# Three tile tables, slot arithmetic on GpSimd and bias columns by ScalarE in a macaron block (FFN, attention, FFN)

**Trace summary.** The page is one execution under the profiler, slowest core; times in us unless marked ns, Lnnn a source line. Parts: engine busy times, 40 slices in busy tenths (PEclk is TensorE's granted clock), DMA queues, the critical chain, the costliest instruction groups (busy, mean ns, idle before and its releaser), DMA issues.

```text
span 478.2 us, 14075 instructions
## 1 busy us (share of the span) xinstructions
PE 427.5 (89%) x4140; PEld 318.0 (66%) x4140; DVE 382.0 (80%) x1055; ACT 349.1 (73%) x782; POOL 349.1 (73%) x561
## 2 busy tenths in 40 slices
PE   7999999989878898999989998998888979899993
PEld 4347999767764565665656665565455559789993
DVE  4786788897888788988889889988888557687772
ACT  4416776777747998989989898888677947467771
POOL 8019898978857988698683974399766807798995
PEclk9899999999999999999999999999999999899998
DMA  7872434251100000000000000000011123223310
GB/s 205 252 290 57 95 86 152 64 178 42 29 25 18 14 15 14 13 8 14 10 14 2 3 3 3 2 13 14 21 36 37 36 54 80 74 71 96 77 33 13
DMA packets 28651, 27.03 MB, mean 57 GB/s; under 512 B 5685, under 2 KB 25948, under 8 KB 28019
## 3 DMA queue, kind: packets, MB, share of 16 engines
q1 hardware_dynamic: 24034, 17.65, 12.4%
q0 software_dynamic: 4544, 8.49, 6.6%
HBM read 16.56 MB, written 12.71 MB: 61 GB/s over the span
## 4 chain that ended last, share of the span: by engine, by line
PE 41%; DVE 23%; issue 12%; POOL 12%; ACT 7%; DMA 2%; DVEq 1%; ACTq 0%; POOLq 0%
DVE Smax L1769 8%; PE PS L862 8%; PE PS L878 8%; PE PS L1005 5%; PE PS L958 5%; PE PS L981 4%; POOL out L632 3%; PE PS L940 3%; POOL Unread L603 2%; DVE St L1388 2%; DMA Pt<-rows,TokI 2%; ACT Pt L1231 2%; PE PS L924 2%; PE PS L917 1%; PE PS L1035 1%
## 5 line engine op out<-in xcount | busy, mean ns | idle before, releaser
L1769 DVE TENSOR_REDUCE Smax<-PS 128x4 f32<-128x1024 f32 x128 | 155.8, 1224 | 30.8 <-PE PS L958 30.0
L1231 ACT ACTIVATE Pt<-PS 128x1024 f32<-128x1024 f32 x128 | 126.4, 1024 | 18.4 <-PE PS L981 15.1
L878 PE MATMUL PS<-W,HsT 128*128 x624 | 85.2, 280 | 3.7 <-DVE Ys L1640 3.6
L862 PE MATMUL PS<-XsT,Ws 128*128 128x128 f32 x624 | 84.0, 278 | 1.0 <-ACT XsT L1135 0.7
L878 PEld LDWEIGHTS PS<-W,HsT 128*128 128x128 f32 x624 | 76.8, 194 | 6.7 <-issue 5.7
L862 PEld LDWEIGHTS PS<-XsT,Ws 128*128 128x128 f32 x624 | 77.3, 194 | 4.5 <-ACT XsT L1135 1.9
L1005 PE MATMUL PS<-Pt,Vg 128*32 128x256 f32 x1024 | 68.5, 385 | 0.4
L705 POOL TENSOR_TENSOR HL<-Rn,Zero 128x512 fp32r<-128x512 f32 x28 | 35.3, 1283 | 38.1 <-DVE Rn L1752 36.6
L610 POOL DMA_INDIRECT Pt<-rows,TokI x39 | 40.3, 1034 | 29.9 <-DVE TokI L1586 19.4
L603 POOL MEMSET Unread<- 128x352 f32 (+1 forms) x140 | 62.0, 443 | 0.2
L958 PE MATMUL PS<-QkT 24*128 24x256 f32 x512 | 59.7, 306 | 2.0 <-DVE Smax L1769 1.7
(11 more groups left out here) (255 smaller groups left out, 725.2 us busy)
## 6 DMA issues: line engine op xcount, KB each, us to landing
AtCol<-slots SPq DMA_DIRECT2D x39, 65.5 KB, 1.9
rows<-XX SPq DMA_DIRECT2D x8, 288.0 KB, 4.3
XX<-x SPq DMA_DIRECT2D x8, 256.0 KB, 4.2
W<-w1T SPq DMA_DIRECT2D x2, 1024.0 KB, 6.2
W<-w2T SPq DMA_DIRECT2D x2, 1024.0 KB, 9.1
mid<-mid_second SPq DMA_DIRECT2D x1, 1472.0 KB
mid<-Ys SPq DMA_DIRECT2D x16, 64.0 KB
QkT<-NmaxT SPq DMA_DIRECT2D x64, 4.0 KB
```

The lines of the kernel that those rows point to most:

```text
L862: last = nc.tensor.matmul(PS[:, h_bank(n) + c // 2, (c % 2) * P:(c % 2 + 1) * P], Ws[:, n % R_WS, c * P:(c + 1) * P], XsT[:, n % 2, :], st ...
L878: last = nc.tensor.matmul(PS[:, y_bank(n), 0:P], HsT[:, n % 2, c, :], W2[:, ds(e * D_FF + c * P, P)], start=(c == 0), stop=(c == FC - 1))
L1231: nc.scalar.activation(Pt[:, m % 2, 2 * pair:2 * pair + 2, :, :].rearrange("p h c t -> p (h c t)"), PS[:, score_bank(m, pair):score_bank(m ...
L1769: nc.vector.tensor_reduce(Smax[:, b % 2, :, at:at + 33:32].rearrange("p t h -> p h t"), PS[:, max_bank(m, pair):max_bank(m, pair) + 2, :]. ...
```

**Starting point.**

| | before |
|---|---|
| median of 3 runs | 482.72 us (481.8 to 483.8) |
| the profiled execution | 479.99 us, span 478.2 us |
| PE busy | 427.5 us (89%) |
| DVE busy | 382.0 us (80%) |
| ACT busy | 349.1 us (73%) |
| POOL busy | 349.1 us (73%) |
| chain that ended last | PE 41%, DVE 23%, issue 12%, POOL 12%, ACT 7% |
| 300 to 340 us | PE 35.77, DVE 34.31, ACT 33.47, POOL 29.50 us busy |
| 370 to 400 us | PE 25.88, DVE 18.33, ACT 20.77, POOL 14.05 us busy |
| 420 to 478 us | PE 50.34, DVE 39.54, ACT 34.83, POOL 48.65 us busy |
| granted TensorE clock | 1.00 from 130 to 400 us, 0.91 from 400 to 420, 0.98 after |

**Task.**

```python
x = x + 0.5 * ffn(layernorm(x))       # first expert stage
x = x + attn(layernorm(x))            # q, k, v, rms norm of q and k, rope, softmax(scores + 1), @ wproj.T
x = x + 0.5 * ffn(layernorm(x))       # second expert stage

def ffn(x):                           # x: 4096 x 128
    logits = x @ Wr.T + br            # 8 experts
    expert_idx = argmax(logits)       # first of equal ones
    h = relu(W1[e] @ x + b1[e])       # for the token's expert e
    return W2[e] @ h + b2[e]
```

**Change tried.**

- A third table. The expert and slot tables of the second stage now come in three parts: tiles 0 to 12 from lots 0 and 1 (step 58), tiles 13 to 18 from lots 0 to 2 (`more_tiles` in step 63, `more_table` in the first tiles), tiles 19 to 38 as before. SyncE fetches each part once the lots it needs are stored.
- The slot arithmetic of each lot (`lot_slots`) is done by GpSimd, with the sum over 8 experts as three halvings; norm and logits of the third lot move from VectorE to GpSimd too, the logits in step 58.
- VectorE makes the running counts of a lot with one scan in place of eight, and the parts of the one-hot choice are spread over several steps. It copies the first three W1 blocks and bias columns of the second stage (`weights`, step 61); from then on ScalarE copies the bias columns.
- The last lot's norm and logits stand on GpSimd ahead of scatter 0 (before: ahead of scatters 3 and 4); its stores stand behind scatter 3 (before: 8), with the pause of 352 columns (before: 480). GpSimd drains in step 29 and ahead of that norm.
- TensorE turns the first two tiles and multiplies the first inside step 64; two groups of filler products go.

```diff
-POOL_NORM_AT = {32: 0, 45: 1}
-POOL_LOGITS_AT = {35: 0, 48: 1}
-NORM_AT = {56: 2}
-INVERSE_AT = {34: 0, 47: 1, 57: 2}
-LOGITS_AT = {57: 2}
-HOT_AT = {37: 0, 49: 1, 57: 2}
-PICK_AT = {38: 0, 50: 1, 57: 2}
-SEEN_AT = {38: 0, 50: 1, 57: 2}
-RANK_AT = {41: 0, 53: 1, 59: 2}
-PLACE_AT = {42: 0, 54: 1, 59: 2}
-STORE_AT = {43 + j: (j,) for j in range(12)} | {55: (12, 13), 56: (14, 15), 57: (16,), 58: (17, 18), 59: (19,),
-                                                60: (20, 21), 61: (22, 23), 62: (24, 25)}
-TABLE_AT = 60
+POOL_NORM_AT = {32: 0, 44: 1, 57: 2}
+INVERSE_AT = {34: 0, 46: 1, 58: 2}
+POOL_LOGITS_AT = {35: 0, 46: 1, 58: 2}
+LARGEST_AT = {38: 0, 50: 1, 59: 2}
+TIES_AT = {39: 0, 51: 1, 59: 2}
+PICK_AT = {42: 0, 51: 1, 59: 2}
+SEEN_AT = {46: 0, 54: 1, 59: 2}
+RANK_AT = {47: 0, 55: 1, 61: 2}
+POOL_SLOT_AT = {47: 0, 55: 1, 61: 2}
+DRAIN_AT, WEIGHTS_AT = 29, 61
+STORE_AT = {48: (0,), 49: (1,), 50: (2,), 51: (3, 4), 52: (5, 6), 53: (7, 8), 54: (9, 10), 55: (11,),
+            56: (12, 13), 57: (14, 15), 58: (16, 17), 59: (18, 19),
+            62: (20, 21), 63: (22, 23, 24), 64: (25,)}
+TABLE_AT, SCALE_AT, MORE_AT = 58, 62, 63
+FIRST_FULL = ROUTE_LOTS[1][1] - N_EXP + 1
 FULL = ROUTE_LOTS[LAST_LOT - 1][1] - N_EXP + 1
 TAIL = 65
 FIRST_ROWS = 3
 PAUSE = 352
 LONG_PAUSE = 480
-STORES_BEHIND = 8
+STORES_BEHIND = 3
 LATE_LOADS = 3
-DRAIN_FIRST = {1: (65,)}
-DRAIN_SECOND = {2: (66, 67), 3: (68,)}
-FILL_TURN, FILL_MAXIMA, FILL_END = {50: 5}, {58: 6}, 9
+TABLES = {FIRST_FULL: 3, FULL: 4}
+DRAIN = {1: (65,), 2: (66, 67), 3: (68,)}
+FILL_MAXIMA = {58: 6}
 FILL_FIRST, FILL_START = (22, 5), 3
-LAST = {"norm": 3, "inverse": 6, "logits": 4, "rank": 9}
+LAST = {"norm": 0, "inverse": 5, "rank": 9}
...
         def tile_expert(k, t):
 
-            return (Exp2I if k and t >= FULL else ExpI)[0:1, t:t + 1]
+            return (Exp2I if k and t >= FIRST_FULL else ExpI)[0:1, t:t + 1]
 
...
             sp.wait_ge(offs_ready, 1)
-            firsts = [first_row(t) for t in range(FIRST_ROWS)]
-            for i in range(LAST_LOT):
-                sp.wait_ge(lot_out[i], 16 * (ROUTE_LOTS[i][1] - ROUTE_LOTS[i][0]))
-            for t in range(FIRST_ROWS):
-                fetch_rows(t, firsts[t])
-            for t in range(FIRST_ROWS, FULL):
+            for i in range(2):
+                lot_stored(i)
+            for t in range(FIRST_FULL):
+                fetch_tile(t)
+            sp.wait_ge(offs_ready, 2)
+            lot_stored(2)
+            for t in range(FIRST_FULL, FULL):
                 fetch_tile(t)
             sp.wait_ge(sent_ready, 1)
             for e in range(N_EXP):
                 first = sp.value_load(SentI[0:1, e:e + 1], min_val=0, max_val=N_EXP * CAP - P)
                 sp.dma_start(slots[ds(first, P), :], Sent[:]).then_inc(sent_out, 16)
-            sp.wait_ge(offs_ready, 2)
+            sp.wait_ge(offs_ready, 3)
             firsts = [first_row(FULL + t) for t in range(FIRST_ROWS)]
             sp.wait_ge(sent_out, 16 * (N_EXP + 1))
-            sp.wait_ge(lot_out[LAST_LOT], 16 * (ROUTE_LOTS[LAST_LOT][1] - ROUTE_LOTS[LAST_LOT][0]))
+            lot_stored(LAST_LOT)
             for t in range(FIRST_ROWS):
                 ring_free(FULL + t)
                 fetch_rows(FULL + t, firsts[t])
@@ -624,7 +652,7 @@
...
                     XX[:, j, 0:ROW], None,
                     bounds_check=N_EXP * CAP - 1, oob_is_err=False).then_inc(lot_out[i], 16)
-                pause(LONG_PAUSE if i == LAST_LOT else PAUSE)
+                pause()
 
...
+            lot_steps = [0]
+
+            def lot_link(ins):
+
+                lot_steps[0] += 1
+                ins.then_inc(lot_links, 1)
+                pool.wait_ge(lot_links, lot_steps[0])
+
+            def over_experts(into, values, r, op):
+
+                lot_link(nc.gpsimd.tensor_tensor(Half[:, r], values[:, r, 0:4], values[:, r, 4:8], op))
+                lot_link(nc.gpsimd.tensor_tensor(Half[:, r, 0:2], Half[:, r, 0:2], Half[:, r, 2:4], op))
+                lot_link(nc.gpsimd.tensor_tensor(into[:, r], Half[:, r, 0], Half[:, r, 1], op))
+
+            def lot_slots(i):
+                r = LOT_ROWS[i]
+                shape = [P, r.stop - r.start, N_EXP]
+                pool.wait_ge(*emptied("rank", i))
+                lot_link(nc.gpsimd.tensor_tensor(Place[:, r], by_tile(SeenE, r), Base[:].unsqueeze(1).to_broadcast(shape), ALU.add))
+                lot_link(nc.gpsimd.tensor_tensor(Place[:, r], Place[:, r], by_tile(HotE, r), ALU.mult))
+                over_experts(SlotF, Place, r, ALU.add)
+                nc.gpsimd.tensor_copy(SlotI[:, r], SlotF[:, r]).then_inc(lot_ready, 1)
+
             def step(n):
...
                     split(norm_seq(n))
+                if n in POOL_LOGITS_AT:
+                    lot_logits(POOL_LOGITS_AT[n])
                 if seq(n, 14) >= DVE_ROPES:
                     rope(seq(n, 14), 1)
                 for j in GATHER_AT.get(n, ()):
                     fetch(j)
...
             for n in range(RAMP_END, END):
                 step(n)
-            nc.gpsimd.drain()
             for t in range(S_TILES):
                 if t == LAST["norm"]:
+                    nc.gpsimd.drain()
                     lot_layernorm(N_LOT + 1 + LAST_LOT)
-                if t == LAST["logits"]:
                     lot_logits(LAST_LOT)
                 scatter(t)
                 if t == STORES_BEHIND:
+                    lot_slots(LAST_LOT)
                     for j in range(*ROUTE_LOTS[LAST_LOT]):
                         place(LAST_LOT, j)
...
                     pe.wait_ge(y_ready, S_TILES)
                 if group(n + MAX_LEAD) and n >= 0:
                     max_scores(n + MAX_LEAD, 0)
+                if n == TAIL - 1:
+                    pe.wait_ge(exp_ready, 2 * n - 1)
+                    begin()
                 if n < 0 or not group(n + QKT_LEAD):
                     small(n)
+                if n == TAIL - 1:
+                    first()
...
             for n in range(RAMP_END, TAIL):
                 step(n)
-            fill_const(FILL_END, 3)
-            experts(1)
+            run()
...
+                    if k:
+                        if t >= R_BS:
+                            act.wait_ge(hA_ready, n - R_BS + 1)
+                            act.wait_ge(hB_ready, relus(n - R_BS + 1))
+                        copy(Bs[:, bias(n), :], B1T[:, ds(e * FC, FC)]).then_inc(bs_ready, 1)
...
             def seen(r):
-                for e in range(N_EXP):
-                    last = nc.vector.tensor_tensor_scan(Seen[:, r, e], OneCol[:, r], Hot[:, r, e], 0.0, ALU.mult, ALU.add)
-                return last
-
-            def slot_numbers(r, groups=()):
-                shape = [P, r.stop - r.start, N_EXP]
-                if groups:
-                    a, b, c = groups
-                    for k, (lo, hi) in enumerate(((0, a), (a, b), (b, c))):
-                        last = tt_(Place[:, lo:hi], Seen[:, lo:hi], Bases[:, k].unsqueeze(1).to_broadcast([P, hi - lo, N_EXP]), ALU.add)
-                    link(last)
-                    past, far = [P, c - a, N_EXP], [P, c - b, N_EXP]
-                    tt_(Lg[:, a:c], Place[:, a:c], Ends[:, 0].unsqueeze(1).to_broadcast(past), ALU.is_ge)
-                    link(tt_(Far, Place[:, b:c], Limit[:].unsqueeze(1).to_broadcast(far), ALU.is_ge))
-                    tt_(Lg[:, a:c], Lg[:, a:c], Jump[:, 0].unsqueeze(1).to_broadcast(past), ALU.mult)
-                    link(tt_(Far, Far, Jump[:, 1].unsqueeze(1).to_broadcast(far), ALU.mult))
-                    link(tt_(Place[:, a:c], Place[:, a:c], Lg[:, a:c], ALU.add))
-                    link(tt_(Place[:, b:c], Place[:, b:c], Far, ALU.add))
-                else:
-                    link(tt_(Place[:, r], Seen[:, r], Base[:].unsqueeze(1).to_broadcast(shape), ALU.add))
+                return nc.vector.tensor_tensor_scan(flat(SeenE, r), FreshLot[:, N_EXP * r.start:N_EXP * r.stop], flat(HotE, r), 0.0, ALU.mult, ALU.add)
...
                 link(ts_(Gap[:], Pad[:], -1.0, float(CAP), ALU.mult, ALU.add))
-                tile_experts(0, FULL, ExpI).then_inc(slots_ready, 1)
+                tile_experts(0, FIRST_FULL, ExpI).then_inc(slots_ready, 1)
                 dve.wait_ge(slots_ready, 2)
-                tile_offsets(0, FULL)
-                nc.vector.tensor_copy(OffI[:, 0:FULL], OffF[:, 0:FULL]).then_inc(offs_ready, 1)
-                link(ts_(End[:], End[:], float(FULL * P), None, ALU.min))
+                tile_offsets(0, FIRST_FULL)
+                nc.vector.tensor_copy(OffI[:, 0:FIRST_FULL], OffF[:, 0:FIRST_FULL]).then_inc(offs_ready, 1)
+                nc.vector.memset(Done[:, N_EXP:N_EXP + 1], 0.0)
+                link(ts_(End[:], End[:], float(FIRST_FULL * P), None, ALU.min))
                 nc.vector.tensor_copy(Done[:, 0:1], End[:, 0:1])
                 link(tt_(Done[:, 1:N_EXP], End[:, 1:N_EXP], End[:, 0:N_EXP - 1], ALU.subtract))
...
+            def more_tiles():
+
+                whole_tiles(Counts[:], False)
```

(161 more changed lines are left out.)

263 lines of the change are left out of this document (120 added, 143 removed).

**Predicted.** It took two places to bind: the seam between attention and the second expert stage, and GpSimd, saturated in the tail. From 482.7 us it took 1.9 (tail) and 1.8 (attention), giving 479.0 us, range 475.5 to 482.0.

**Outcome.** The edit hardly moved the run time (-0.48%).

The changed kernel takes 479.22 us (median of 20 runs, 478.5 to 481.09) against 482.19 us before (20 runs, 479.09 to 489.36). The ratio is 0.9952, with a 95% interval of 0.9935 to 0.9969: 2.3 us faster, 1.5 to 3.1. (The two medians lie 2.97 us apart; the ratio leaves out the two slow executions of the kernel before, of over 489 us.) The profiled execution took 478.6 us, and that of the kernel before 479.99, one of its shortest: places read from these two traces differ by less than the medians do.

A forecast was written before the change was run, and what follows sets the result against it.

The forecast's parts named there:

- the main mechanism: Tail: GpSimd is saturated and must still make 39 scatters and 6 stores, so only 1.9 us reaches the last scatter.
- The step with the norm: Tail: GpSimd's scatters wait for the last lot's norm and logits, until 397.8 us; four scatters then bring 404.4.
- The attention term: Attention loop: VectorE loses short scans, slot operations and the third lot's norm and logits; 1.8 us, reaching the end in full.
- The seam: Between attention and second expert stage: fetching tiles 0 to 12 earlier closes it, first up-product about 383, 5 us sooner.
- The small terms of the tail: GpSimd's tail: slot arithmetic 2.0 us, six stores of 1.55 us each, scatter 4 at 415.8, scatter 38 at about 471.4.
- The slower case: Tail: scatters start late, a backlog of some 11 tiles holds the 15 row buffers, TensorE starves; 485 us, chance of slower 0.06.
- the bias columns on ScalarE: Second expert stage: these and the slower norm cost nothing, as TensorE gets about 7 us of slack behind GpSimd.

**Why the prediction was right, and which steps of it missed.**

The forecast was 479.0 us; 479.22 was measured. The direction is right and so is the main mechanism, that GpSimd sets the end and lets little through. That the time fits within 0.2 us is in part luck. The gain forecast was 3.7 us from 482.7, the median of three executions, while 2.3 us (1.5 to 3.1) were measured, from a median of 482.19 over twenty. And two misses cancel: attention gave more than forecast, the start of the second expert stage less.

**What set the end was GpSimd, and that was foreseen.** From the stores of the last lot on it issues indirect DMAs one behind another, 1.66 us each, to the end. It is shown: cutting only the memset behind each scatter from 480 to 352 columns took the changed kernel from 479.22 to 474.7 us. The main cause of the small gain (2.3 us, although the first up-product comes 8.55 us sooner) is that GpSimd now has 35 scatters and six stores left behind the last lot's rank, where it had 30 scatters and six stores. That each scatter behind the rank costs its full length is shown too: with two of them moved ahead of it (norm behind scatter 1, stores behind scatter 5) the kernel took 475.82 us, 3.4 less, and 2 x 1.66 is 3.3. The sum from the two profiled executions (of 479.99 and 478.6 us; 0.93 us of its first row is only that attention began sooner in the second):

| | us |
|---|---|
| rank of the last lot on VectorE, 410.58 to 402.36 | -8.22 |
| from the rank to the first store, 5.11 to 3.40 (slot numbers in one piece on GpSimd instead of spread over two tiles of VectorE, where TensorE was also at half clock) | -1.71 |
| six stores, 9.88 to 9.48 (shorter memset) | -0.40 |
| five more scatters behind the stores: 34 intervals in 56.33 against 29 in 47.69 | +8.64 |
| last scatter, 473.26 to 471.57 | -1.69 |

**The step with the norm was wrong as to its reason.** The prediction let the scatters begin behind the last lot's norm and logits and took that as the start of the chain, at 397.8 us less the 1.8 of attention: 396.0; measured 396.50. The number held, by the two misses that cancel, but this wait sets nothing: with the norm put behind scatter 1 the first two scatters started sooner, GpSimd then waited 2.9 us for the rank, and the kernel took 479.09 us. The start of the chain is the rank, at tile 9. Only with the stores moved back by two scatters too (behind scatter 5) did the time fall, to 475.82 us. In the changed kernel the two coincide: the memset behind scatter 3 ended at 403.04 and the rank was there at 402.5 (`Base`, 402.36 + 0.15).

**The attention term was too small.** I put VectorE's relief at 1.8 us; 4.05 us were measured from step 0 to step 63. Putting the choice and the counts back into two neighbouring steps for the first two lots cost 1.5 us, in the steps and in the median alike: that much of it is shown to be the spreading, and to reach the end about in full. The remaining 2.5 us belong to what that run left changed: the slot numbers off VectorE, one scan for eight, the third lot's norm and logits moved, and the five filler products of step 50 gone. They were not tried one by one. The trace points at two of them: steps 42, 44 and 54, around the rank and the slot numbers, were 0.5 to 0.6 us longer before and not in that run; and step 51 took 5.02 us before, but 4.06 with the choice bunched and no filler.

**The seam closed less than forecast, and attention's surplus hid it.** I let the second expert stage start 5 us sooner by the earlier fetch, besides attention's 1.8, so 6.8 us sooner at tile 5. Measured at tile 5, at the start of VectorE's share of its bias and relu, are 6.45 us (400.33 to 393.88), but 4.98 of them come from attention, whose last step began that much sooner in that execution. The seam itself gave 1.5 us there, and 3.6 of the 8.55 at the first up-product. It did not close: the first fetch needs lot 1's last store, which GpSimd issues at 373.04, and the rows are there at 378.5. TensorE idled for 2.64 us, and products of attention stand behind that wait, in the order of its instructions; they began only 0.78 us sooner than attention's last ones before. Then TensorE's granted clock fell to half (1.2 of 2.4 GHz) for 3.4 us: the first eight up-products took 1.74 us instead of 1.16, and the sixteen products of step 63 1.94 instead of 1.07, 1.45 us together. Before, TensorE idled for 2.15 us ahead of the rank and then ran at half clock for 3.4 us too, from 411.0 to 414.4, behind the rank (410.58). The stretch is as long as it was, but now it lies ahead of the event that the end hangs on. Chain of waits after, start and us:

```profile
373.04 2.55 DMA slots<-XX,SlotI
...
376.67 1.81 DMA AtCol<-slots
```

Busy time and granted clock in that stretch (its length, busy us of TensorE, its weight load, VectorE, ScalarE and GpSimd, granted clock, DMA share, GB/s):

```profile
380.00:383.60 3.60, 3.60 (x26) 2.00 (x25) 3.04 (x14) 1.52 (x5) 3.26 (x6) 0.53 0.47 109
```

And the stretch at half clock before:

```profile
411.00:414.40 3.40, 3.40 (x19) 3.40 (x18) 1.52 (x8) 1.21 (x5) 2.37 (x4) 0.50 0.22 64
```

The early fetch itself is worth much: with SyncE waiting for three lots again the changed kernel took 491.15 us (one execution), and its last scatter started 12.6 us later.

**The small terms of the tail.** Slot arithmetic until the first store was estimated at 2.0 us and took 2.7 (403.04 to 405.76: six operations in 1.95 and 0.81 until the store). The six stores took 9.5 us where I had 9.3. The 34 intervals behind took 56.3 us where I had 55.6; 0.3 of this is a slip of mine, as 34 times 1.645 us is 55.9, and for the rest most intervals were 1.66 us and a few 1.71 to 1.77. With the 0.5 us at scatter 0 these make the 2.0 us by which the last scatter came later than 469.6, the place where 1.9 + 1.8 us of gain would have put it.

**The slower case did not come.** GpSimd fell some ten tiles behind (scatter 4 at 415.24, when VectorE was at the output of tile 14) and the row buffers were reused later, but the last output was written 10.7 us ahead of the last scatter, where I had 7, and relief of GpSimd alone shortened the kernel. For the kernel before I had TensorE some 1 us behind GpSimd as the next limit, and that holds: with the shorter memset there the scatters fell to TensorE's pace near the end, and the distance from the last output to its scatter went from 2.03 to 0.96 us. The kernel before then took 479.75 instead of 482.41 us, which is more than this room; the rest stays open. That the bias columns on ScalarE cost nothing was not tried by a run of its own.

How the profile names the limit deserves a word. The Trainium skill, page "Perfetto Trace Analysis", section "Identifying the Most-Contended Engine", says to find it by occupancy, with TensorE judged by its MFU (its useful work over its peak) and the busy share of its weight loads and not by that of its matmuls, and to optimize that engine first. Over the whole span the busy shares put VectorE first (79%), ahead of GpSimd (75%) and the weight loads (66%). In the stretch from 392.4 to 472.5 us, where the end is made, GpSimd has 70.2 us, the weight loads 66.0 and VectorE 50.9, and the rule, taken for that stretch, agrees with the runs.

**What to carry to other kernels.**

Find the last event that everything behind an engine depends on (here the rank of the last lot), and count what that engine still has to issue behind it; here two scatters moved ahead of that event were free, and each one left behind it cost its full 1.66 us. When an early phase is made shorter, look for what the saturated engine can now do in the hole that opens: here GpSimd idled 5.7 us while two outputs were ready or nearly so, and the hole was worth 3.4 us when the point of the next wait was moved along with it, and nothing without. VectorE had 0.2 us of slack per maximum in attention (30.7 us ahead of 128), so its short routing work was best spread, one operation or two per step; in a row it held up the maxima behind it and cost 1.5 us over two lots. And what stands behind a wait in an engine's order waits along: attention's last products, put behind TensorE's wait for rows, began only 0.78 us sooner than before.

**What the runs showed of the hardware.**

An indirect store of GpSimd, 0.97 to 1.1 us in the tail, took 1.21 us at 373.04, and the 352-column memsets around it 0.58 instead of 0.41, just while VectorE copied 128x512 blocks from and to SBUF (372.11 to 374.51):

```profile
372.11 0.44 DVE L1768 COPY Ws<-W 128x512 f32 x1 [0.32 <-issue]
372.30 0.58 POOL L631 MEMSET Unread<- 128x352 f32 x1
```

The Trainium skill, page "GPSIMD Engine Reference", section "Specifications", says that GpSimd's access to SBUF is shared with VectorE, with contention for VectorE's two-port modes and for instructions with two SBUF inputs. The traces agree as far as they go: two memsets of 0.58 to 0.59 us stand beside these copies in the changed kernel and in all five variants of it, and none of that length elsewhere, while the kernel before with the shorter memset, which has no such copies on VectorE, has none over 0.42. No run took the copies alone away. The same copy takes ScalarE 0.63 us and VectorE 0.44, 0.43 and, for the third, which overlaps a memset, 0.66.

The end that the profile shows of such a store is not its landing: issued at 373.04 and done by 374.25, it released the fetch only at about 375.6 (2.55 us in the chain). The Trainium skill, page "Perfetto Trace Analysis", section "DMA Instruction — SWDGE (GPSIMD)", says that the profiler's end is that of the descriptors' writing and not of the data's moving; the trace agrees.
